# Scaled low parts from a small factor, PSUM operands on VectorE, and new engine orders in a hypergraph layer with two layer norms

**Trace summary.** How to read it: one execution, slowest core, us unless ns; L and a number is a source line. 1 busy time by engine, 2 the same in 40 slices (tenths; PEclk the granted TensorE clock), 3 DMA queues, 4 the chain that set the end, 5 groups by cost and what they waited for, 6 DMA issues and landing times.

```text
span 66.6 us, 1091 instructions; the slowest of 8 cores (65.4 to 66.6 us)
## 1 busy us (share of the span) xinstructions
PE 53.7 (81%) x298; PEld 45.9 (69%) x298; DVE 52.6 (79%) x133; ACT 35.3 (53%) x82; POOL 40.1 (60%) x50
## 2 busy tenths in 40 slices
PE   4999996975999898849999879979999779956000
PEld 4996295955889476649788668959999579944000
DVE  0081338999799999999999999998996827999720
ACT  0081729850973995285789189176350591414510
POOL 3001593994289988049569811899994699601800
PEclk9999999999999999999999999999999999999975
DMA  0999999700000000002720740470047104000444
GB/s 0 252 133 223 334 348 328 245 31 0 0 0 0 0 5 10 0 5 46 200 70 3 180 132 0 108 200 7 10 88 186 41 0 157 0 0 0 162 145 170
DMA packets 4903, 6.36 MB, mean 95 GB/s; under 512 B 673, under 2 KB 3233, under 8 KB 4898
## 3 DMA queue, kind: packets, MB, share of 16 engines
q1 hardware_dynamic: 4464, 6.03, 32.8%
q10 hardware_dynamic: 434, 0.27, 1.3%
HBM read 3.15 MB, written 1.05 MB: 63 GB/s over the span
## 4 chain that ended last, share of the span: by engine, by line
PE 43%; DVE 34%; POOL 8%; issue 8%; ACT 2%; POOLq 1%; DVEq 0%
PE s_ps L835 16%; PE y_ps L835 9%; PE o_ps L841 6%; DVE HTb_lo L576 5%; DVE pre L612 4%; PE z_ps L835 4%; POOL w1t_lo L273 4%; PE o_ps L835 3%; DVE blocks_turned L620 3%; DVE S_lo L582 3%; DVE skip L656 3%; PE z_ps L845 3%; POOL x_lo L269 2%; DVE beta_sum L695 2%; DVE bn_h L624 2%
## 5 line engine op out<-in xcount | busy, mean ns | idle before, releaser
L305 POOL TENSOR_TENSOR t_lo<-turned,t_hi 128x512 fp32r<-128x512 f32 x8 | 10.2, 1293 | 4.0 <-ACT t_hi L462 3.9
L576 DVE SCALAR_TENSOR_TENSOR HTb_lo<-HT,be,HTb_hi 128x256 fp32r<-128x256 f32 x8 | 8.3, 1070 | 2.6 <-ACT HTb_hi L383 2.5
L269 POOL TENSOR_TENSOR x_lo<-x_in,x_hi 128x512 fp32r<-128x512 f32 x4 | 5.4, 1355 | 4.7 <-ACT x_hi L388 4.7
L462 ACT ACTIVATE t_hi<-turned 128x512 fp32r<-128x512 f32 x8 | 4.7, 622 | 3.9 <-DMA turned<-blocks_turned 3.9
L835 PE MATMUL z_ps<-w1t_hi,a_hi 128*128 128x512 f32 x16 | 5.7, 440 | 0.7 <-DVE pre L612 0.6
L612 DVE SCALAR_TENSOR_TENSOR pre<-z_ps,dn,b_all 128x512 f32<-128x512 f32 x8 | 5.7, 739 | 0.0
L561 DVE TENSOR_SCALAR_CACHE_REDUCE HT<-adj_in 128x256 fp32r<-128x256 f32 x8 | 3.1, 411 | 3.2 <-DMA adj_in<-adj_t 3.2
L620 DVE STREAM_TRANSPOSE blocks_turned<-hid 128x512 f32<-128x512 f32 x8 | 5.4, 692 | 0.3 <-ACT hid L443 0.3
L291 POOL TENSOR_TENSOR skip<-x_in,b_half 128x512 f32<-128x512 f32 x4 | 5.5, 1380 | 0.0
L835 PE MATMUL z_ps<-w1t_lo,a_hi 128*128 128x512 f32 x16 | 5.5, 425 | 0.0
L835 PE MATMUL z_ps<-w1t_hi,a_lo 128*128 128x512 f32 x16 | 5.2, 431 | 0.0
(11 more groups left out here) (100 smaller groups left out, 162.2 us busy)
## 6 DMA issues: line engine op xcount, KB each, us to landing
turned<-blocks_turned SPq DMA_DIRECT2D x16, 128.0 KB, 2.6
x_in<-x SPq DMA_DIRECT2D x4, 256.0 KB, 7.7
adj_in<-adj_t SPq DMA_DIRECT2D x3, 256.0 KB, 8.0
out<-skip SPq DMA_DIRECT2D x3, 256.0 KB, 2.1
w1t_in<-w1t SPq DMA_DIRECT2D x2, 256.0 KB, 6.8
w2t_in<-w2t SPq DMA_DIRECT2D x1, 512.0 KB, 8.2
adj_in<-adj_t ACTq DMA_DIRECT2D x1, 128.0 KB, 2.6
adj_in<-adj_t SPq DMA_DIRECT2D x1, 128.0 KB, 2.5
```

Source lines behind the costliest of these rows:

```text
L269: pool.tensor_tensor(x_lo[:, n], x_in[:, n], read(x_hi[:, n]), ALU.subtract).then_inc(xlo_made, 1)
L305: pool.tensor_tensor(by_quarter(t_lo[:, n % RING, b]), by_feature(n, b), by_quarter(read(t_hi[:, n % RING, b])), ALU.subtract).then_inc(tl ...
L462: act.activation(by_quarter(t_hi[:, n % RING, b]), by_feature(n, b), ACT.Copy).then_inc(thi_made[b], 1)
L576: dve.scalar_tensor_tensor(out=HTb_lo[:, n, e, 0:C], in0=read(HT[:, n, e]), scalar=be[:, n, e:e + 1], in1=read(HTb_hi[:, n, e, 0:C]), op0= ...
```

**Starting point.**

- time, median of 3 runs: 68.29 us (68.06 to 68.74)
- the profiled execution: its time / its span on the slowest core: 68.85 us / 66.6 us
- spans of the 8 cores: 65.4 to 66.6 us
- busy: TensorE / VectorE / GpSimd / ScalarE: 53.7 / 52.6 / 40.1 / 35.3 us
- chain that ended last: TensorE 43%, VectorE 34%, GpSimd 8%, issue 8%
- `beta_sum`, VectorE: first step / three further steps: 1.25 us / 2.3 us, mean 763 ns
- `dn`, VectorE, 128x2: the one at 21.22 us / mean of four: 0.15 us / 723 ns
- `a_lo` (128x512) / last `y_lo` (128x256) on VectorE, mean: 669 ns / 424 ns
- `var_h`, `var_o` of 128x2 on VectorE: 1.1 us (x4), 1.0 us (x3)

**Reference program.**

```python
def hypergraph_conv(x, adj, W, b):
    H = (adj != 0).astype(x.dtype)
    w = adj.reshape(N, -1)[:, :C]                 # first row of adj
    xw = jnp.einsum('ncd,hd->nch', x, W)
    Dn = jnp.einsum('nce,ne->nc', H, w)
    Dn = jnp.where(Dn > 0, 1.0 / Dn, 0.0)
    Be = H.sum(axis=1)
    Be = jnp.where(Be > 0, 1.0 / Be, 0.0)
    m = Be[:, :, None] * jnp.einsum('nce,nch->neh', H, xw)
    return Dn[:, :, None] * jnp.einsum('nce,neh->nch', H, m) + b

h = jax.nn.relu(hypergraph_conv(x, adj, W1, b1))  # 256 -> 512 features
h = layer_norm(h, gamma, beta)
y = hypergraph_conv(h, adj, W2, b2)               # 512 -> 256 features
x = _layernorm(x + (y + x))                       # without gain and shift
```

**Change tried.** The low part of the scaled edges is no longer the scaled edge minus its high part. The factor `be` itself is cut into `be_hi` and `be_lo` (ScalarE and GpSimd, 128x2), and VectorE multiplies the 0/1 matrix by `be_lo`, with an accumulated output that nobody reads. The node scale reads the degrees from PSUM, the beta sum is accumulated in PSUM, the gain is centred into the banks of y and o, and its low parts move from GpSimd to VectorE. The two variance additions and the output shift move from VectorE to GpSimd. The scaled y of graph 2 stays in its bank, and the low parts of y of graphs 2 and 3 are made by VectorE. ScalarE does a one-column copy first. The hidden product is given out in three parts, four warming products are added between real ones, and the orders of all engines are new.

```diff
+    Y_IN_BANK = {(2, 0), (2, 1)}
...
-        beta_w2_ps = y_ps[:, 0:D]
+        beta_sum_ps = y_ps[:, 0:D]
+        beta_w2_ps = y_ps[:, D:2 * D]
+        centred_ps = (y_ps[:], o_ps[:])
...
+        def y_tile(n, b):
+
+            return y_of[b] if (n, b) in Y_IN_BANK else y_all[:, n % RING, b]
...
+            def cut_factor(n):
+                pool.wait_ge(behi_made, n + 1)
+                pool.tensor_tensor(be_lo[:, n], be[:, n], read(be_hi[:, n]), ALU.subtract).then_inc(belo_made, 1)
+
+            def hidden_var(n):
+                for b in range(B):
+                    if (n, b) in SQUARED:
+                        pool.wait_ge(squares_made, squared_so_far(n))
+                    else:
+                        pool.wait_ge(mvh_made[b], bn_so_far(n, b))
+                pool.tensor_tensor(var_h[:, n], mv_h[:, n, :, 1], hid_eps[:], ALU.add).then_inc(varh_made, 1)
+
...
             def cut_y(n, b):
                 pool.wait_ge(yhi_made[b], n + 1)
-                pool.tensor_tensor(y_lo[:, n, b], y_all[:, n % RING, b], read(y_hi[:, n, b]),
-                                   ALU.subtract).then_inc(ylo_made[b], 1)
+                pool.tensor_tensor(y_lo[:, n, b], y_tile(n, b), read(y_hi[:, n, b]),
+                                   ALU.subtract).then_inc(ylo_made[n][b], 1)
+
+            def out_var(n):
+                for b in range(B):
+                    pool.wait_ge(mvo_made[b], n + 1)
+                pool.tensor_tensor(var_o[:, n], mv_o[:, n, :, 1], out_eps[:], ALU.add).then_inc(varo_made, 1)
+
+            def out_shift(n):
+                pool.wait_ge(rstdo_made, n + 1)
+                pool.wait_ge(minus_mean_made, n + 1)
+                pool.tensor_tensor(shift_o[:, n], minus_mean_o[:, n], rstd_o[:, n], ALU.mult).then_inc(shift_made, 1)
...
             cut_row0(0)
+            cut_factor(0)
             cut_x(0)
+            cut_row0(1)
+            cut_factor(1)
+            cut_w1(1)
+            cut_w1(0)
+            cut_row0(2)
+            cut_x(1)
+            cut_factor(2)
             make_skip(0)
-            cut_row0(1)
-            cut_w1(0)
-            cut_w1(1)
-            cut_x(1)
-            cut_row0(2)
             cut_x(2)
+            make_skip(1)
+            cut_x(3)
+            cut_factor(3)
...
+            def cut_factor(n):
+                act.wait_ge(be_made, n + 1)
+                act.activation(be_hi[:, n], be[:, n], ACT.Copy).then_inc(behi_made, 1)
+
...
-                act.activation(g_hi[:, part], gain[:, part], ACT.Copy).then_inc(ghi_made, 1)
+                act.wait_ge(centred, 1 + 2 * k)
+                act.activation(g_hi[:, part], centred_ps[k], ACT.Copy).then_inc(ghi_made, 1)
...
+            def out_minus_mean(n):
+                for b in range(B):
+                    act.wait_ge(mvo_made[b], n + 1)
+                act.activation(minus_mean_o[:, n], mv_o[:, n, :, 0], ACT.Copy, scale=-1.0).then_inc(minus_mean_made, 1)
...
             act.dma_start(adj_in[:, 0, 1], adj_t[0, :, 1]).then_inc(first_adj_loaded[1], 16)
+            act.wait_ge(consts_made, 1)
+            act.activation(warm[:], ones[:, 0:1], ACT.Copy)
             act.dma_start(biases[:], b1_b2).then_inc(biases_loaded, 16)
             act.dma_start(affine[:], gamma_beta).then_inc(affine_loaded, 16)
             cut_row0(0)
+            cut_factor(0)
+            scale_edges(0, 1)
+            cut_x(0)
+            cut_row0(1)
+            cut_s(0, 1)
+            cut_s(0, 0)
+            keep_b1()
+            cut_factor(1)
+            scale_edges(1, 0)
+            scale_edges(1, 1)
+            cut_w1(1)
+            cut_a(0)
+            cut_w1(0)
             keep_b2()
-            cut_x(0)
-            scale_edges(0, 1)
-            keep_b1()
-            cut_s(0, 0)
-            cut_s(0, 1)
-            cut_row0(1)
-            cut_w1(0)
-            cut_w1(1)
-            scale_edges(1, 1)
-            scale_edges(1, 0)
-            cut_x(1)
-            cut_row0(2)
-            cut_a(0)
-            halve_affine()
             cut_s(1, 1)
             cut_s(1, 0)
+            cut_row0(2)
+            cut_x(1)
+            scale_edges(2, 0)
+            halve_affine()
             cut_x(2)
+            cut_factor(2)
+            cut_row0(3)
+            weigh_gain(1)
+            weigh_gain(2)
+            scale_edges(2, 1)
...
-                dve.wait_ge(htbhi_made[e], n + 1)
-                dve.scalar_tensor_tensor(out=HTb_lo[:, n, e, 0:C], in0=read(HT[:, n, e]), scalar=be[:, n, e:e + 1],
-                                         in1=read(HTb_hi[:, n, e, 0:C]), op0=ALU.mult,
-                                         op1=ALU.subtract).then_inc(htblo_made[e], 1)
+                dve.tensor_scalar(HTb_hi[:, n, e, 0:C], read(HT[:, n, e]), be[:, n, e:e + 1], 0.0,
+                                  ALU.mult, ALU.add, accum_out=spare_hi[:, n, e:e + 1]).then_inc(htbhi_made[e], 1)
+
+            def scale_edges_lo(n, e):
+
+                dve.wait_ge(belo_made, n + 1)
+                dve.tensor_scalar(HTb_lo[:, n, e, 0:C], read(HT[:, n, e]), be_lo[:, n, e:e + 1], 0.0,
+                                  ALU.mult, ALU.add, accum_out=spare_lo[:, n, e:e + 1]).then_inc(htblo_made[e], 1)
...
-                dve.scalar_tensor_tensor(out=dn[:, n], in0=degree_safe[:, n], scalar=TINY, in1=degree_inv[:, n],
+                dve.scalar_tensor_tensor(out=dn[:, n], in0=s_ps[:, :, C], scalar=TINY, in1=degree_inv[:, n],
                                          op0=ALU.is_gt, op1=ALU.mult).then_inc(dn_made, 1)
...
-            def hidden_var(n):
-                for b in range(B):
-                    if (n, b) in SQUARED:
-                        dve.wait_ge(squares_made, squared_so_far(n))
-                    else:
-                        dve.wait_ge(mvh_made[b], bn_so_far(n, b))
-                dve.tensor_scalar(var_h[:, n], mv_h[:, n, :, 1], EPS, None, ALU.add).then_inc(varh_made, 1)
-
             def scale_y(n, b):
 
                 dve.wait_ge(rstdh_made, n + 1)
                 dve.wait_ge(beta_kept, 1)
                 dve.wait_ge(y_done[b], n + 1)
-                if n >= RING:
-                    dve.wait_ge(ylo_made[b], n - RING + 1)
-                dve.scalar_tensor_tensor(out=y_all[:, n % RING, b], in0=y_of[b], scalar=rstd_h[:, n, b:b + 1],
+                if n >= RING and (n, b) not in Y_IN_BANK:
+                    dve.wait_ge(ylo_made[n - RING][b], 1)
+                dve.scalar_tensor_tensor(out=y_tile(n, b), in0=y_of[b], scalar=rstd_h[:, n, b:b + 1],
                                          in1=beta_w2[:], op0=ALU.mult, op1=ALU.add).then_inc(y_kept[b], 1)
 
-            def cut_last_y(b):
-                dve.wait_ge(yhi_made[b], N)
-                dve.tensor_tensor(y_lo[:, N - 1, b], y_all[:, (N - 1) % RING, b], read(y_hi[:, N - 1, b]),
-                                  ALU.subtract).then_inc(last_ylo_made[b], 1)
+            def cut_y(n, b):
+                dve.wait_ge(yhi_made[b], n + 1)
+                dve.tensor_tensor(y_lo[:, n, b], y_tile(n, b), read(y_hi[:, n, b]),
+                                  ALU.subtract).then_inc(ylo_made[n][b], 1)
...
-                    dve.tensor_scalar(beta_sum[:, 0], w2t_in[:, 0], half_affine[:, 1, 0:1], None,
+                    dve.tensor_scalar(beta_sum_ps, w2t_in[:, 0], half_affine[:, 1, 0:1], None,
                                       ALU.mult).then_inc(beta_summed, 1)
                 else:
                     dve.wait_ge(beta_summed, h)
-                    dve.scalar_tensor_tensor(out=beta_sum[:, h], in0=w2t_in[:, h], scalar=half_affine[:, 1, h:h + 1],
-                                             in1=beta_sum[:, h - 1], op0=ALU.mult, op1=ALU.add).then_inc(beta_summed, 1)
+                    dve.scalar_tensor_tensor(out=beta_sum_ps if h < HB - 1 else beta_sum[:], in0=w2t_in[:, h],
+                                             scalar=half_affine[:, 1, h:h + 1], in1=beta_sum_ps, op0=ALU.mult,
+                                             op1=ALU.add).then_inc(beta_summed, 1)
 
             def centre_gain(k):
+
+                if k == 0:
+                    dve.wait_ge(gain_averaged, 1)
+                    dve.wait_ge(beta_kept, 1)
+                    dve.tensor_tensor(y_ps[:].rearrange("p (h d) -> p h d", h=2), gain[:, 0:2],
+                                      gain_mean_ps.unsqueeze(1).broadcast_to([P, 2, D]), ALU.add).then_inc(centred, 1)
+                elif k == 1:
+                    dve.tensor_tensor(o_ps[:, D:2 * D], gain[:, 3], gain_mean_ps, ALU.add).then_inc(centred, 1)
+                else:
+                    dve.wait_ge(centred, 2)
+                    dve.tensor_tensor(o_ps[:, 0:D], gain[:, 2], gain_mean_ps, ALU.add).then_inc(centred, 1)
+
+            def cut_g(k):
                 part = slice(2 * k, 2 * k + 2)
-                dve.wait_ge(gain_averaged, 1)
-                dve.tensor_tensor(gain[:, part], gain[:, part], gain_mean_ps.unsqueeze(1).broadcast_to([P, 2, D]),
```

(275 more changed lines are left out.)

124 lines of the change are left out of this document (44 added, 80 removed).

**Estimate beforehand.** VectorE sets the pace from 22.98 to 38.65 us, TensorE is fuller after. Path terms of 2.5, 1.5, 1.5 and 1.5 us give 7 us; 3 us off for TensorE and later data leaves 4: 64.2 us, between 61.8 and 67.2.

**Outcome.** Change in run time: -7.7%.

| | before | after |
|---|---|---|
| time, median | 68.35 us (68.06 to 68.74) | 63.15 us (62.76 to 64.17) |
| ratio after to before | | 0.9234, 95% interval 0.9166 to 0.9302 |
| the profiled execution: time / span of the slowest core | 68.85 / 66.6 us | 63.07 / 60.9 us |
| spans of the 8 cores | 65.4 to 66.6 us | 57.5 to 60.9 us |
| busy: TensorE / VectorE / GpSimd / ScalarE | 53.7 / 52.6 / 40.1 / 35.3 us | 50.5 / 44.5 / 37.4 / 36.6 us |

What follows compares the result with a forecast made beforehand.

Steps and rivals of the forecast that it cites:

- the sum: On the path: front 2.5, low parts 1.5, beta and node scale 1.5, later stretch 1.5, 7 us; less 3, leaving 4.
- the front's gain: At the front: table load hidden behind loads, scaled edges of block 1 not behind x_hi; first product about 2.5 us earlier.
- the deduction: 3 us taken off the 7 us: TensorE's 19.85 us at the end stay, earlier gaps about 2 us, later data must arrive.
- VectorE's account: VectorE saves about 4.6 us on low parts, up to 2.3 node scale, about 2 beta sums, 1.5 variances; about 3 added.
- VectorE as the limit up to the first projection: From 22.98 to 38.65 us VectorE sets the pace, busy 15.63 of 15.67 us; TensorE has 13.49 us.
- The way to the other side: Gain's low parts on VectorE come behind the fourth a_lo, gate every projection; end 69.5 us. Slower by over 1%: 0.05.

**Why the prediction was right.**

The forecast was 64.2 us between 61.8 and 67.2 us, from 68.3 us; measured were 63.15 us, ratio 0.9234 (0.9166 to 0.9302). The range held, the likeliest value was 1 us too high (68.3 less the 4 us of the sum is 64.3 us, a tenth above what was forecast). Two terms of the sum, the front's gain and the deduction, were each wrong by 2 to 3 us and nearly cancelled, so part of the closeness is luck. The forecast set the short and the mean duration of one shape against each other and never said what made them differ; the runs showed that it is GpSimd.

**Main cause: VectorE no longer waits for GpSimd's running instruction.** Before, an edge low part with two SBUF inputs took 0.47 us where GpSimd was free at its start and up to 1.56 us beside a busy one, and 1.07 us on average over all eight; the node scale of two columns took 0.15 us or up to 1.0 us. With only the low parts made from one SBUF input and a small factor, in the old orders, the kernel took 64.86 us (ratio 0.9435, 0.9358 to 0.9513); with the beta sum in PSUM as well, it took 63.85 us (0.9262, 0.9168 to 0.9357). That is 4.7 of the 5.2 us, with no order changed but for the small cut of the factor put in, and VectorE was busy 5.3 us less. The new form also drops a wait for ScalarE's scaled block; by the first product of `a_ps`, 0.9 us earlier with the low parts alone changed, that is at most about 0.9 us. The other way round, all new orders with the three old forms took 67.95 us, a time without a ratio; its median core took 62.4 to 63.4 us in every execution against 58.2 to 59.5 us of the changed kernel. The two kinds of operation were seen in the same place of the old orders, beside the same GpSimd work: one input with an accumulated output 0.48 us, two inputs 0.77 us for two columns.

**VectorE's account was right in sum, less so in its parts.** Forecast were 4.6 us saved by the low parts, 2.3 us by the node scale, about 2 us by the beta sum and 1.5 us by the variances, with 3 us added, 7.4 us net. Measured were 52.6 - 44.5 = 8.1 us net: the low parts went from 8.3 us to 3.6 + 0.7 = 4.3 us, the node scale from 2.9 to 0.6 us, the beta sum from 3.5 to 1.9 us, the variances from 2.4 to 0.3 us. What came was 2.2 us and not 3 us: of the four low parts of y (0.42 us each) two had stood on VectorE before.

**VectorE as the limit up to the first projection was right.** From the first product of `z_ps` to the first projection the kernel before took 41.05 - 16.69 = 24.4 us, with VectorE busy 23.8 us of them, the kernel after 35.58 - 16.12 = 19.5 us. On the slowest core those 4.9 us are nearly all of the gain. On the median core they are half of it: its first product of `z_ps` comes at 12.2 us instead of 16.0 us, its first projection at 32.8 us instead of 40.4 us.

**The front term, 2.5 us, was mis-sized.** The first product of `s_ps` does start 2.6 us earlier (5.36 against 7.99 us), but on the slowest core the first product of `a_ps` starts only 1.3 us earlier and that of `z_ps` 0.6 us earlier. So the metric got 0.6 us of the 2.5 us. The new order of ScalarE puts the first row of graph 1 ahead of the high part of S of graph 0:

```profile
8.67 0.21 ACT HTb_hi L424
8.88 0.55 ACT S_hi L472 x2
```

These are two lines of the chain of waits after. Graph 1's load landed at 8.65 us on that core, and TensorE stood idle 1.65 us. With S put ahead again the kernel took 62.07 us (ratio 0.9029, 0.8969 to 0.9089). The other part is the clock: on the slowest core it was granted at 0.50 from about 9 us, still within that idle time, to 15.7 us, and at 1.00 on the fastest, whose first product of `z_ps` was at 11.85 us, 4.3 us ahead of the slowest. In the kernel before, the low clock was no matter of one core. A pair of products of `a_ps` took 0.63 us on every core, as on the slow core now, and takes 0.40 us on the fastest now:

```profile
10.80:14.00 3.20, 3.16 (x15) 3.19 (x16) 3.20 (x10) 2.78 (x7) 2.82 (x4) 1.00 0.72 241
...
11.82 0.63 PE L835 MATMUL a_ps<-S_lo,x_hi 128*128 128x256 f32 x2
...
12.81 0.63 PE L890 MATMUL a_ps<-S_hi,x_lo 128*128 128x256 f32 x2
...
8.29 0.40 PE L890 MATMUL a_ps<-S_hi,x_lo 128*128 128x256 f32 x2
```

The first two lines are of the slowest core before: its clock column shows 1.00, its products have the duration that belongs to 0.50, and so the column is not to be trusted there. The third is the slowest core after, the last its fastest. So on the five of eight cores whose products kept the short duration, a part of the front's gain can be that TensorE now runs at the higher of its two clock levels. No run takes the added warming products out, so whether they or the closer order did this is not shown.

The 1.28 us table load, which the forecast counted among the front's gains, is worth nothing alone: with it put early in the old kernel the time was 68.94 us (ratio 1.0052).

**The 3 us taken off for TensorE did not come.** The last stretch, from the first projection to the end of the last product, was 19.9 us before and is 19.2 us now. This part of the argument, that the last stretch stays, was right; the loss was expected ahead of it, where TensorE's gaps turned out to be room: from the first product of `z_ps` to the first projection its idle time fell from 2.4 to 1.1 us. So an overrated front (1.9 us of the 2.5 us did not come) and an overrated loss cancelled each other for the most part.

**The way to the other side did not come.** The low parts of the gain on VectorE, 0.68 us each, come behind the fourth `a_lo` only in part. From the end of that `a_lo` to the first projection it was 1.3 us before and is 1.65 us now, 0.35 us and not several.

**Where the new orders' gain is.** In the executions that the ratios go by, the kernel with the two forms and the old orders has a median core of 60.8 to 62.0 us and a slowest one of 61.4 to 62.3 us; the changed kernel has 58.2 to 59.5 us and 60.6 to 61.1 us. By its other parts the change takes about 2.5 us off the median core and 1 us off the slowest, and the time goes from 63.85 to 63.15 us. These parts were not separated further. The metric sees the core whose load lands late or whose clock falls. Why the clock falls on one core and not on another with the same instructions stays open: with S of graph 0 put ahead of graph 1's load it still fell to 0.50 at about 8.2 us on one core, whose TensorE had had no gap over 0.1 us since its first product at 5.9 us, and later on two others.

**What to carry to other kernels.**

Where one group of VectorE has a mean two or three times its shortest, and the operation reads two SBUF tensors (or is a fast one-input form), set its start and end against GpSimd's instructions: if it ends with them, change the operands, one to PSUM or to a per-partition factor with an accumulated output, before touching any order. A form and an order can remove the same wait, so undoing one of them alone can show nothing; test both corners. Read the clock also from the duration of one shape of product, as the clock column alone can mislead: 0.63 us for a pair under a column of 1.00 here. When the metric is the slowest core, look at the spread of spans as well, and do not let the first graph's chain stand behind the second graph's load in an engine's order.

**What was not expected of the hardware.**

- A multiply with one SBUF input waits beside GpSimd too, when it is in its faster form: 0.34 to 0.36 us beside an idle GpSimd, up to 1.17 us beside a busy one, while the same multiply with an accumulated output takes 0.46 to 0.48 us in all of the changed kernel, idle GpSimd or busy, plus 0.08 us for the read. The Trainium skill, "VectorE: DVE Perf Modes", § The perf-mode tier table, lists a doubled rate for `tensor_scalar` on fp32 in SBUF; the trace agrees in direction only, 0.36 us against 0.47 us at 256 columns.
- The wait is for the end of GpSimd's instruction, also where VectorE's is small: an operation on two columns waited 0.62 us.
- In the changed kernel the granted clock fell to 0.50 for 6.8 us on one core and for a shorter time on two others. With S of graph 0 put ahead of graph 1's load, two cores of one execution were 3.6 us apart by their first `z_ps`, 0.6 us of it already at their first `a_ps`, the rest while one had 0.50 and the other 1.00.
- GpSimd gained as well, without fewer columns per operation: its 128x2 `HTb_lo` went from 289 to 202 ns on average and `skip` from 1380 to 1302 ns. That it had waited for VectorE in turn is the likely reading; no run here separates it.
